# A state-space layer, attention and experts on eight cores: the bf16 rows of negated maxima move from VectorE to GpSimd, and the pieces of every engine get a new order

## The diff under test

There are two parts. First, VectorE keeps only the reduction over a unit's key ranges, which now negates by itself, into one of two buffers; the copy, subtraction, copy and subtraction that make the three bf16 rows are issued on GpSimd, with a new semaphore between the two. Second, the numbers that order the pieces are replaced by a table with one number for every piece and every pair or tile, on all engines and for the uses of the shared banks. Early strips have two lists now, one for TensorE's fills and one for VectorE's reads. Three strips instead of two come between the last strip of a unit and its "m", and three instead of two entries of that list follow the first "m" before the attention steps begin.

```diff
-EARLY_RUNS = ((120.7, 1), (121.7, 6), (123.0, 1), (125.4, 1), (126.7, 3), (139.5, 1), (140.7, 2), (141.7, 1),
-              (143.5, 1), (150.1, 1), (161.4, 4), (200.0, 2))
+FILL_AT = (97.3, 99.6, 99.8, 100.7, 103.1, 103.3, 106.4, 108.4, 108.7, 109.2, 112.3, 114.0, 115.8, 117.6,
+           118.0, 119.5, 119.8, 120.1, 121.0, 122.1, 123.9, 125.1, 126.8, 127.9)
+READ_AT = (99.4, 100.7, 101.8, 102.9, 105.4, 106.5, 107.7, 111.0, 112.7, 113.8, 115.0, 116.1, 117.2, 118.3,
+           119.5, 120.6, 122.3, 123.4, 125.0, 126.2, 127.3, 128.4, 129.6, 130.7)
-AFTER_MAX = 2
+AFTER_MAX = 3
...
-    LEAD_AT = (-10.8, 31.4, 64.4, 95.7)
-    TILE_AT = (-2.7, 15.8, 32.2, 47.0, 64.8, 78.9, 96.3, 110.5)
-    TAIL_AT = (0.1, 32.5, 63.4, 95.7)
...
+        todo += [(at, part, n) for places, part in pieces for n, at in enumerate(places)]
...
-            tails=[(25.5, mean_of_y), (27.3, gate_y), (37.7, add_output), (37.8, gate_h2), (41.2, shift_h2),
-                   (54.0, first_rest), (63.2, second_rest)],
-            tiles=[(1.1, mix_heads(0)), (1.3, mix_heads(1)), (4.3, decay_y_off), (6.5, add_state), (9.4, add_y)],
+             ((46.8, 66.6, 87.1, 100.5), mean_of_y),
+             ((48.6, 67.1, 87.9, 104.0), gate_y),
+             ((53.7, 78.1, 93.4, 108.9), add_output),
+             ((58.9, 80.4, 95.2, 110.5), gate_h2),
+             ((60.6, 81.0, 96.0, 112.2), shift_h2),
+             ((68.2, 87.4, 104.8, 121.7), first_rest),
+             ((77.6, 89.0, 110.1, 124.6), second_rest),
+             ((24.9, 38.2, 54.8, 56.7, 76.3, 81.6, 84.1, 90.3), mix_heads(0)),
+             ((26.8, 42.5, 55.9, 61.1, 76.9, 82.2, 89.5, 94.5), mix_heads(1)),
+             ((36.4, 43.2, 57.4, 62.0, 79.3, 84.9, 91.0, 96.6), decay_y_off),
+             ((37.8, 46.5, 55.5, 66.7, 75.9, 83.7, 92.2, 98.0), add_state),
+             ((39.3, 45.7, 59.7, 64.8, 82.9, 86.2, 92.6, 98.4), add_y)],
+            early=[(at, lambda n: early(dve, n)) for at in READ_AT])
...
-        half = 1 if u < 2 else 2
+        half = 1 if u < 2 else 3
...
+        for u in range(UNITS):
+            parts = max_rows[:, u % 2, :, :, :].rearrange("p t i (o d c) -> p t i o d c", o=2, c=STACK)
+            part = [parts[:, :, :, :, d, MAX_ROW] for d in range(PARTS)]
+            largest, rest = of_heads(neg_max[:, u % 2, :]), of_heads(max_rest[:])
+            pool.wait_ge(max_reduced, u + 1)
+            if u >= 2:
+                pool.wait_ge(strip_filled, number["m", u - 2] + 1)
+            in_max.add(POOL.tensor_copy(part[0], largest))
+            in_max.settle(pool)
+            in_max.add(POOL.tensor_tensor(rest, largest, part[0], ALU.subtract))
+            in_max.settle(pool)
+            in_max.add(POOL.tensor_copy(part[1], rest))
+            in_max.settle(pool)
+            POOL.tensor_tensor(part[2], rest, part[1], ALU.subtract).then_inc(max_split, 1)
...
-                    dve.wait_ge(strip_filled, number["m", of - 2] + 1)
-                else:
-                    dve.wait_ge(max_rows_zeroed, 1)
...
+                    dve.wait_ge(max_split, of - 1)
                 entry_read(dve, entry)
-                in_max.add(V.tensor_reduce(max_all[:], row_max[:, of, 0:len(ranges), :].rearrange("p r m -> p m r"),
-                                           AXX, ALU.max))
-                in_max.settle(dve)
-                in_max.add(V.tensor_scalar(part(0), of_heads(max_all[:]), -1.0, None, ALU.mult))
-                in_max.settle(dve)
-                in_max.add(V.scalar_tensor_tensor(out=of_heads(max_rest[:]), in0=of_heads(max_all[:]), scalar=-1.0,
-                                                  in1=part(0), op0=ALU.mult, op1=ALU.subtract))
-                in_max.settle(dve)
-                in_max.add(V.tensor_copy(part(1), of_heads(max_rest[:])))
-                in_max.settle(dve)
-                V.tensor_tensor(part(2), of_heads(max_rest[:]), part(1), ALU.subtract).then_inc(max_split, 1)
+                V.tensor_reduce(neg_max[:, of % 2, :], row_max[:, of, 0:len(ranges), :].rearrange("p r m -> p m r"),
+                                AXX, ALU.max, negate=True).then_inc(max_reduced, 1)
```

More of the change, by code:

```diff
@@ L36 @@
 UNITS = HALVES * QUADS
-EARLY_RUNS = ((120.7, 1), (121.7, 6), (123.0, 1), (125.4, 1), (126.7, 3), (139.5, 1), (140.7, 2), (141.7, 1),
-              (143.5, 1), (150.1, 1), (161.4, 4), (200.0, 2))
-EARLY_AT = [place for place, count in EARLY_RUNS for _ in range(count)]
-AFTER_MAX = 2
+FILL_AT = (97.3, 99.6, 99.8, 100.7, 103.1, 103.3, 106.4, 108.4, 108.7, 109.2, 112.3, 114.0, 115.8, 117.6,
[3 more added lines that the diff above has]
+AFTER_MAX = 3
 OF_TILES = (2, 3, 6)
@@ L105, in state_space_and_qkv, with run @@
     SUMS = 4 + NB - 1
-    LEAD_AT = (-10.8, 31.4, 64.4, 95.7)
-    TILE_AT = (-2.7, 15.8, 32.2, 47.0, 64.8, 78.9, 96.3, 110.5)
-    TAIL_AT = (0.1, 32.5, 63.4, 95.7)
     DECAYS = 3
-    def run(leads=(), tiles=(), tails=(), early=()):
+    def run(pieces, early=()):
         todo = [(at, part, n) for n, (at, part) in enumerate(early)]
-        for steps, starts in ((leads, LEAD_AT), (tiles, TILE_AT), (tails, TAIL_AT)):
-            todo += [((at, *first)[-1 if n == 0 else 0] + start, part, n)
-                     for at, part, *first in steps for n, start in enumerate(starts)]
+        todo += [(at, part, n) for places, part in pieces for n, at in enumerate(places)]
         for _, part, of in sorted(todo, key=lambda entry: entry[0]):
             part(of)
[L124 to L130, removed]
+    USES_AT = (
+        {"xn": (5.0, 20.2, 34.0, 54.2),
+         "bc": (7.7, 23.8, 36.1, 55.5),
+         "cs": (11.2, 29.7, 45.1, 70.1),
+         "g": (49.7, 74.1, 89.4, 105.6),
+         "out": (51.5, 75.8, 92.3, 107.3),
+         "n2": (63.9, 83.9, 99.2, 115.0),
+         "qv": (66.1, 85.7, 102.4, 118.4)},
+        {"dt": (6.1, 22.1, 36.9, 57.2),
+         "x": (12.1, 27.0, 41.4, 62.4),
+         "sums": (15.6, 30.1, 45.7, 68.7),
+         "z": (18.0, 33.0, 48.0, 71.0),
+         "k": (66.7, 86.3, 102.0, 116.7)})
+    number = [{(use, u): n for n, (_, use, u) in enumerate(sorted((at, use, u) for use, places in uses.items()
+                                                                  for u, at in enumerate(places)))} for uses in USES_AT]
     def bank_free(engine, at, use, u):
@@ L426, in load_qk @@
             sp.dma_start(keep["q"][:, :, of_q], q_pairs[:, :, of_q]).then_inc(q_loaded[v], 16)
-        run(leads=[(-66.4, build_segments), (-66.3, late_loads)],
-            tails=[(66.1, store_qk), (80.9, load_qk)])
+        run([((14.4, 35.1, 48.7, 74.6), build_segments),
+             ((37.1, -34.9, -1.9, 29.4), late_loads),
+             ((76.6, 87.4, 104.2, 120.4), store_qk),
+             ((78.4, 92.2, 112.7, 127.2), load_qk)])
     def scalar(act):
@@ L607, in second_part @@
             nc.scalar.copy(qk_part[:, 1, :], qk_rest[:]).then_inc(part1_ready, 1)
[L609 to L615, removed]
+        run([((6.3, 21.3, 34.1, 54.3), modulate),
+             ((17.9, -7.6, 25.4, 56.7), other_rstd),
+             ((6.8, -19.3, 13.7, 45.0), negate_A),
+             ((9.7, 25.6, 40.6, 59.5), copy_channels(0, 'bc', slice(2, 4))),
+             ((8.5, 25.0, 39.4, 61.0), softplus_exp),
+             ((14.0, 28.1, 44.0, 63.9), copy_channels(1, 'x', slice(0, 2))),
+             ((9.1, 27.0, 40.4, 63.8), softplus_ln),
+             ((17.4, 31.7, 47.3, 68.5), decay),
+             ((19.1, 35.4, 52.5, 75.7), silus),
+             ((47.7, 67.9, 87.5, 100.8), rstd_of_y),
+             ((49.1, 71.3, 88.7, 104.6), scale_y),
+             ((50.8, 75.1, 91.2, 106.6), copy_gT),
+             ((55.3, 79.4, 94.7, 110.2), rstd_of_x1),
+             ((61.2, 81.7, 96.7, 112.8), rms_of_h2),
+             ((62.9, 82.8, 97.8, 113.9), scale_h2),
+             ((65.4, 84.5, 101.3, 116.1), copy_n2T),
+             ((66.9, 86.5, 103.6, 119.7), first_part),
+             ((67.6, 87.2, 103.3, 120.3), copy_v),
+             ((72.5, 88.1, 105.5, 122.4), second_part),
+             ((22.1, 24.0, 39.5, 51.3, 58.8, 72.8, 79.9, 85.0), copy_rows),
+             ((20.9, 37.4, 45.5, 55.9, 70.8, 77.1, 80.6, 89.7), exponential(0)),
+             ((25.1, 37.9, 52.0, 58.3, 73.4, 78.4, 81.1, 91.7), exponential(1)),
+             ((35.2, 42.0, 56.4, 62.3, 79.1, 83.7, 90.2, 95.2), copy_y)])
     def gpsimd(pool):
@@ L656, in scale_state @@
                                ALU.mult).then_inc(state_scaled, 1)
-        run(tiles=[(13.1, inputs_of_tile), (24.0, scale_state)])
+        run([((18.1, 33.5, 41.8, 54.1, 61.6, 73.6, 82.4, 89.8), inputs_of_tile),
+             ((32.8, 41.2, 53.5, 61.0, 73.0, 81.7, 89.2, 96.7), scale_state)])
     def vector(dve, early):
@@ L913, in second_rest @@
             V.tensor_tensor(qk_part[:, 2, :], qk_rest[:], qk_part[:, 1, :], ALU.subtract).then_inc(split_ready, 1)
[L915 to L918, removed]
-            tails=[(25.5, mean_of_y), (27.3, gate_y), (37.7, add_output), (37.8, gate_h2), (41.2, shift_h2),
```

(90 more changed lines are left out.)

## The computation

```python
h = layernorm(x) * (1 + ca) + sa                 # x: (4, 1024, 128), float32
x = x + ga * mamba2(h)                           # 32 heads of 8, state 128, tokens in order
h = layernorm(x) * (1 + cb) + sb
# mamba2: projection, causal convolution of 4 taps, silu, then per head
#   Y_diag = C B^T * exp(segsum(A dt)) * X, Y_off = C * state * exp(cumsum), state updated per chunk
# then layernorm, times silu(z), output projection
# ffn(h):
a = h + softmax(q k^T / sqrt(8)) v @ wo.T         # of rmsnorm(h), 16 heads of 8
y = a + sum over the top 2 of 8 experts of share_e * (silu(n w1_e) * (n w3_e)) @ w2_e   # n = rmsnorm(a)
x = x + gb * y
```

## Baseline

| what | before |
|---|---|
| median of 3 runs | 292.06 us (290.48 to 292.51) |
| the profiled execution, its own time | 291.5 us |
| its span, slowest core | 289.7 us |
| spans of the cores | 286.6 to 289.7 us |
| granted TensorE clock, mean, of the dies | 0.898, 0.890 |
| busy: PE, DVE, ACT, POOL | 232.8, 225.5, 161.3, 61.6 us |
| chain that ended last | PE 48%, DVE 20%, issue 13%, POOL 9%, ACT 8% |

### Its profile

The page is one execution under the profiler, slowest core; times in us unless marked ns, Lnnn a source line. Parts: engine busy times, 40 slices in busy tenths (PEclk is TensorE's granted clock), DMA queues, the critical chain, the costliest instruction groups (busy, mean ns, idle before and its releaser), DMA issues.

```text
span 289.7 us, 6534 instructions; the slowest of 8 cores (286.6 to 289.7 us)
## 1 busy us (share of the span) xinstructions
PE 232.8 (80%) x2512; PEld 147.3 (51%) x2512; DVE 225.5 (78%) x541; ACT 161.3 (56%) x293; POOL 61.6 (21%) x88
## 2 busy tenths in 40 slices
PE   1886699499877778746463899999999899999994
PEld 1555547385554445403120444444444437989993
DVE  1498887798999868799989979898898823458554
ACT  3565486138929762512310468989889795646210
POOL 9003537706644868200000000000000000000000
PEclk9987959658999998965755589999999999999999
DMA  5947210001001644111426760000000000000000
GB/s 109 231 122 117 57 14 3 2 0 16 5 0 12 160 109 122 34 29 25 107 70 127 216 224 2 3 3 0 2 2 0 2 2 0 2 1 1 20 0 18
DMA packets 26643, 14.28 MB, mean 49 GB/s; under 512 B 13332, under 2 KB 25236, under 8 KB 26228
## 3 DMA queue, kind: packets, MB, share of 16 engines
q1 hardware_dynamic: 26612, 13.86, 19.9%
HBM read 11.04 MB, written 3.60 MB: 51 GB/s over the span
## 4 chain that ended last, share of the span: by engine, by line
PE 48%; DVE 20%; issue 13%; POOL 9%; ACT 8%; DMA 1%; SPq 0%; DVEq 0%; POOLq 0%; ACTq 0%
PE bank L1465 9%; PE bank L1452 8%; DVE row_max L1603 8%; PE bank L1435 5%; PE bank L1481 4%; PE bank L1385 4%; POOL x_pad L638 4%; POOL x_to L648 3%; PE bank L964 2%; DVE row_max L1607 2%; ACT seg_mix L1552 2%; DVE conv L781 2%; DMA w_modT<-in_wmod 1%; PE bank L1039 1%; PE bank L1393 1%
## 5 line engine op out<-in xcount | busy, mean ns | idle before, releaser
L1552 ACT ACTIVATE seg_mix<-bank 128x1024 f32<-128x1024 f32 x64 | 62.5, 1025 | 25.1 <-PE bank L1435 24.8
L1607 DVE TENSOR_REDUCE row_max<-bank 128x1 f32<-128x512 f32 (+1 forms) x72 | 45.9, 683 | 4.5 <-PE bank L1385 4.2
L1385 PE MATMUL bank<-k,q 64*128 64x512 bf16 (+1 forms) x160 | 36.8, 420 | 12.2 <-DVE row_max L1603 11.4
L1452 PE MATMUL bank<-seg_mix,v 128*32 128x256 f32 x512 | 35.1, 393 | 0.0
L1603 DVE TENSOR_REDUCE row_max<-bank 128x2 f32<-128x1024 f32 (+1 forms) x28 | 32.4, 1214 | 0.4 <-PE bank L1385 0.4
L1435 PE MATMUL bank<-q,k 64*128 64x256 bf16 x256 | 28.3, 283 | 1.1 <-ACT seg_mix L1552 0.7
L781 DVE SCALAR_TENSOR_TENSOR conv<-pre,conv_w,conv 128x256 f32<-128x256 f32 x48 | 24.0, 558 | 1.5 <-ACT conv L486 1.5
L1385 PEld LDWEIGHTS bank<-k,q 64*128 64x128 bf16 x160 | 10.3, 105 | 26.8 <-DVE row_max L1603 19.5
L1684 DVE TENSOR_TENSOR seg_rhs<-seg_rhs,bank 128x512 f32<-128x512 f32 x16 | 11.0, 687 | 16.7 <-ACT seg_rhs L1537 15.3
L1537 ACT ACTIVATE seg_rhs<-bank 128x512 f32<-128x512 f32 x16 | 9.6, 597 | 23.5 <-PE bank L1465 23.4
L638 POOL TENSOR_TENSOR x_pad<-rows,dt 32x256 f32<-32x256 f32 x32 | 20.9, 653 | 2.0
(11 more groups left out here) (204 smaller groups left out, 447.0 us busy)
## 6 DMA issues: line engine op xcount, KB each, us to landing
k<-k_stack SPq DMA_DIRECT2D x3, 512.0 KB, 4.7
q<-q_stack SPq DMA_DIRECT2D x4, 256.0 KB, 4.3
x_pad<-in_w_T SPq DMA_DIRECT2D x1, 1024.0 KB, 8.1
xc<-in_w_T SPq DMA_DIRECT2D x1, 1024.0 KB, 11.1
x_to<-in_w_T SPq DMA_DIRECT2D x1, 1024.0 KB, 13.1
seg_rhs<-in_neg_delta SPq DMA_DIRECT2D x4, 192.0 KB
k_stack<-qk_part SPq DMA_DIRECT2D x4, 192.0 KB, 2.3
x_all<-in_u_own SPq DMA_DIRECT2D x1, 512.0 KB, 6.1
```

The costliest lines, as they stand in the source:

```text
L1385: last = MM(bank[:, bank_of[entry] + beside, i * (end - begin):(i + 1) * (end - begin)], q[half_rows(odd), pair, queries(of, slice(t * P, ...
L1452: last = MM(bank[32 * h:32 * h + 32, 6, 0:COLS], v_pad[:, kt, u % QUADS * HEADS + h, :], probs[:, n % RING, slot_of(h), :], start=(kt == 0 ...
L1552: A(probs[:, n % RING, :, :].rearrange("p h s -> p (h s)"), bank[:, 2 * (n % 2):2 * (n % 2) + 2, :].rearrange("p k s -> p (k s)"), ACT.Exp ...
L1607: V.tensor_reduce(row_max[:, of, r, t * HEADS + heads.start:t * HEADS + heads.stop:heads.step], frm.rearrange("p (h s) -> p h s", h=len(he ...
```

## Timing with the edit

Change in run time: -1.4%.

The kernel after takes 287.25 us (median of 4 runs, 286.26 to 288.14), before 291.81 us on the same occasion (4 runs); the ratio is 0.9856 with a 95% interval of 0.9817 to 0.9895, so it is faster by 1.4%. In a second series, on one chip together with experiments 5 to 7, it came out at 288.40 us against 292.10 us, ratio 0.9848 (0.9767 to 0.9930). Medians are over all executions of a kernel; the ratios leave out a few in which some cores ran at a lower clock throughout.

The account below looks back on a forecast made before the run. VectorE was taken to set the pace until the attention steps, TensorE to be fullest in them. The terms 4 + 1 + 0.8 - 0.8 - 0.7 = 4.3 us gave 287.8 us, range 281.0 to 293.5 us.

Parts of the forecast that it names:

- the new order: State-space tiles and last tail: a third to a half of VectorE's 9.2 us idle time won, 4 us.
- the small operations off VectorE: Attention steps: four operations per unit go to GpSimd; the seven units where TensorE is fuller counted as 1 us saved.
- the handover of the first unit: Before the first attention step: GpSimd's handover gives back the 0.8 us saved by taking one unit's operations off VectorE.
- one more strip ahead of the attention steps: Just before the attention steps: the added strip costs 0.7 us, by estimate.
- that VectorE's waits inside the tiles would shrink by 4 us: Two stretches of the tiles, VectorE idle 4.65 and 4.52 us: a third to a half won, 4 us with the last tail.
- the strips placed singly between the last tail's pieces: Last tail: single strips between its pieces replace a run of strips going first; part of the 4 us.
- The way to the other side: Tiles: strict order leaves VectorE or TensorE behind late pieces, 0.5 us a tile; near 297 us; slower by over 1%: 0.15.

Follow-up runs that it names:

- experiments 5 to 7: 5: after, strips in run, pair 2's rest ahead, 296.74 us; 6: before, rest behind last y, 291.53 us; 7: after, old places in attention steps, 289.38 us.

## Looking back

### Why the prediction was right in the time and wrong in its steps

**The time.** I forecast 287.8 us (281.0 to 293.5) and the kernel takes 287.25 us, 4.6 us less than before. I summed 4 us for the new order, got by shrinking VectorE's waits in the state-space tiles, and 1 us for the small operations off VectorE; the handover of the first unit was to cancel out, and one more strip ahead of the attention steps was to cost 0.7 us. Measured apart, the new order alone, with the rows still on VectorE, took 289.95 us, 1.9 us less than before, and GpSimd's rows alone took 291.78 us, nothing less. That the sum came out near 4.6 us is in part luck.

**The main cause: the new table of the state-space layer.** With this table alone (the places of the layer's pieces and of the early strips), the rows on VectorE and the old places in the attention steps, the kernel took 288.57 us against 291.81 us, ratio 0.9885 (0.9841 to 0.9928); the whole change has 0.9856. In the median core of the kernel after, VectorE starts y of the last tile ("the last y") at 117.3 us instead of 121.5, and ScalarE the first exponential of the attention steps at 157.1 us instead of 161.8. So what I forecast for the tiles and the last tail, 4 us, had the size right ahead of the attention steps.

**The step that failed: that VectorE's waits inside the tiles would shrink by 4 us.** They hardly did. Up to the last y, VectorE had 22.3 us of idle time before and 21.6 us after; 3.7 us of the 4.2 us is busy time. One stretch that I had counted on got worse: idle 8.00 us between 40 and 60 us, 4.65 before, with this wait in it in the kernel after:

```profile
50.03 0.69 DVE L847 TENSOR_TENSOR seg_mix<-seg_mix,cb_block 128x512 f32<-128x512 f32 x1 [5.97 <-ACT seg_mix L527]
```

The busy time fell in three ways, by the durations of single instructions ahead of the last y, median of the cores. Two instructions of 0.7 us together, which make the rest of the third pair's q and k (what their first bf16 part leaves), went behind it. The other 255 are the same and took 2.3 us less (111.4 us with the moved two, 108.5 us without). And they overlap by 0.5 us more. The clearest case of shorter instructions is the one that adds the shift to h2, the normalised input of the attention, with two of its inputs in SBUF. In the kernel before and in the kernel after, core 5 (ns min/median/max):

```profile
L898 DVE SCALAR_TENSOR_TENSOR h_all<-h_all,rstd,gate_rows x8: 344/441/786, 71.6 to 140.2; 128x128 f32<-128x128 f32 x8
```

```profile
L918 DVE SCALAR_TENSOR_TENSOR h_all<-h_all,rstd,gate_rows x8: 333/344/528, 76.0 to 133.7; 128x128 f32<-128x128 f32 x8
```

Over the eight cores, ahead of the last y, all 48 of them ran beside a GpSimd instruction before: half took 351 to 457 ns, the other half 711 to 789 ns. After, 37 of 48 ran with GpSimd idle, at 342 ns in the median. The convolution's instructions took 476 ns with GpSimd idle and 845 ns beside it, in the median before; 86 of 384 ran beside it before and 56 after, and their sum per core fell from 26.7 to 25.0 us. The products that make seg_mix (the decays times C B^T) went the other way (beside GpSimd for over half of their time: 104 of 128, before 40), and their sum rose from 11.9 to 13.2 us. The Trainium skill, "SBUF — State Buffer", section "Who interferes with whom", says that a VectorE instruction with two SBUF inputs contends with a GpSimd instruction that reads SBUF. The trace agrees for the shift of h2, 342 ns alone against 711 ns and more for half of those beside GpSimd; it does not show why the other half stayed under 460 ns.

**A second cause beside it, TensorE's clock, which the prediction left out.** From 8 us to the last y, averaged over the cores, the granted clock stood at the lower of its two levels (1.2 GHz) for 26 us before and 19 us after. It was the same 26 us in all three kernels with the old table, and 17 to 20 us in all seven with the new one. Compared at equal time at that level, the new table ends the tiles earlier by less: of the cores with 20 to 21 us there, the four with the old table have their last y at 120.5 us in the median, the nineteen with the new table at 119.0 us, 1.5 us apart, while the medians of all cores are 120.9 and 117.7 us. A straight line through the cores with the new table has the last y 0.35 us later for each further us at the lower level. So, by this comparison, about half of the earlier last y may be the clock's. No run changed the clock by itself, and which piece of the new order brings it up is open.

**The last tail: named as a detail, it is what carries the gain to the end.** I had named the strips placed singly between the last tail's pieces as a part of the 4 us. The stretch from the last y to the first cast into q (the first unit's maxima are then ready) is only 0.8 us shorter than before (38.2 against 39.0 us). But with the strips put back in runs, and all else as after, the kernel took 292.74 us, slower than before by 0.5% (0.2 to 0.8), with 42.2 us in this stretch and VectorE idle 5.2 us in it (1.5 us after, 1.8 us before). Of the 5.5 us that this costs, 4.0 are in this stretch and 1.3 in the first eight attention steps, where TensorE's clock was at its lower level for 7.0 us in the median core instead of 3.2. The new table leaves the q and k of the third pair until behind the tiles; they and the last pair's gating are then needed soon, and a run of seven strips, 8 us long, holds both back. Moving that one rest ahead of the run made it 296.74 us, since its input was 3.3 us from ready; moving the same piece behind the last y in the kernel before changed nothing (291.53 us). The gain is one of the two orders together, not of either piece. The old tiles with single strips in the last tail were not tried.

**Small operations off VectorE: no gain by themselves, where I had counted 1 us.** With GpSimd's rows alone the kernel took 291.78 us against 291.81 us, so it was 0: TensorE was the fuller engine, and VectorE's time turned into idle time. The new places of the maxima between the attention steps I had not priced beyond the one more strip. They cost: from the eighth step on, the steps took 66.8 us with the new order and VectorE's rows, 65.0 before. There GpSimd's rows bring 1.6 us, to 65.2 us, so the two together bring nothing from the eighth step on. The first eight steps took 9.8 us in the kernel after and 10.9 us both before and with VectorE's rows in the new order, and part of that 1.1 us is the clock: it stood at the lower level for the first 3.2 us of them in the median core after, and for 5.4 and 6.3 us in the other two. On cores where it had risen within 1.1 us, the eight steps took 8.8 to 9.2 us after and 9.4 us with VectorE's rows. A gain put at 1 us that is 0 by itself, and an unpriced loss that the same operations give back, left a sum near the forecast.

**The handover of the first unit: right within 0.4 us.** I had 0.8 us saved and 0.8 us lost. From VectorE's reduction to its first cast it took 2.25 us before (158.40 to 160.65) and 2.62 us after (155.52 to 158.14), 0.4 us longer. Before and after, core 5:

```profile
158.40 0.18 DVE L1625 TENSOR_REDUCE max_all<-row_max 128x8 f32<-128x24 f32 x1
...
160.65 0.69 DVE L1639 CAST q<-bank 128x512 bf16<-128x512 f32 x1
```

```profile
155.52 0.18 DVE L1693 TENSOR_REDUCE neg_max<-row_max 128x8 f32<-128x24 f32 x1
155.62 1.22 DVE L1681 TENSOR_REDUCE row_max<-bank 128x4 f32<-128x1024 f32 x1
158.14 0.69 DVE L1698 CAST q<-bank 128x512 bf16<-128x512 f32 x1 [1.30 <-PE bank L1452]
```

**One more strip ahead of the steps: nothing where I had 0.7 us.** The list that stands ahead of the steps counts the first "m" itself, so that two strips instead of one follow it. From the first cast to the first exponential it takes 1.48 us in both kernels, on core 5 from 160.65 to 162.13 and from 158.14 to 159.62:

```profile
162.13 1.02 ACT L1552 ACTIVATE seg_mix<-bank 128x1024 f32<-128x1024 f32 x1 [13.95 <-PE bank L1435]
```

```profile
159.62 1.02 ACT L1609 ACTIVATE seg_mix<-bank 128x1024 f32<-128x1024 f32 x1 [15.38 <-PE bank L1492]
```

**The way to the other side.** I had a strict order that doesn't meet the durations, at 297 us. It is real: two moved sets of pieces, in the last tail and not in the tiles, came out slower than before, at 292.74 and 296.74 us. The table as it stands avoids it.

### What to carry to other kernels

When an engine is nearly full, compare not only its idle time but the sum of its single instructions before and after: here the same 255 instructions took 2.3 us less where more of VectorE's two-input instructions ran with GpSimd idle. Compare the granted clock as well, stretch by stretch, before crediting an order with a gain: cores that agreed in it were only 1.5 us apart where the medians of all were 3.2 us apart. In a strictly ordered stream, filler work (here strips of 1.2 us) should stand a few at a time ahead of pieces that other engines wait for: with one there the engine waited 3.3 us for its input, with four it did not, and with eight the others waited for it. Work taken off an engine that isn't the fullest brought nothing alone, but it paid for another change that would have cost; measure the two parts apart and together before crediting either.

### What the runs showed of the hardware that was not expected

The instruction that shifts h2 (128x128, float32) took 342 ns with GpSimd idle; beside it, half took 351 to 457 ns and half 711 to 789 ns. GpSimd's durations ahead of the last y summed to 63.4 us before and 66.5 us after, for the same 88 instructions, while VectorE's fell by 2.3 us. A copy, a subtraction, a copy and a subtraction of 128x8 elements took 873 ns on GpSimd and 738 ns on VectorE, nearer to each other than I had thought. The same eight attention steps took 8.8 to 9.2 us on cores whose granted clock rose to its upper level within 1.1 us, and 10.3 to 11.1 us on cores where that took 5.3 to 7.0 us, in one execution of the kernel after.
